# Reordering the prologue of a graph layer: one scale step for all nodes, statistics first, rows scaled by VectorE

### What does this kernel compute?

```python
deg = max(segment_sum(1, dst), 1)
h = relu(layernorm(x))
f = project_in(h) * attr / sqrt(deg)      # two 64x64 matrices, scalars and vectors
m = project_res(h) * attr
ew = silu(edge_attr_10 @ W1) @ W2          # 256 weights for each edge
msg = products(ew, f[src], edge_attr_4)    # gathered rows, six groups of 64
mid = segment_sum(msg, dst) / sqrt(deg)
x + c_s * m + c_x * project_out(mid) * attr
```

### What does the change do?

The statistics of all 25 tiles are computed ahead of the first scaled row, with one square root and one scale step instead of two. ScalarE normalises all tiles (a ring of six buffers) and copies the transposes before it; it scales only tiles 13, 16, 19 and 22, where it had every third. TensorE warms up on an identity in two passes of four 32-column strips, without waiting for the projection weights, and its transposes and projections are interleaved anew. The preparation of w2 moves ahead of the degrees, the first two loads of edge features move ahead in the queue, and the stores of the table and of the edge features interchange places.

```diff
-        def scaled_by_act(t):
-            return t % 3 == 1
+        ACT_TILES = (13, 16, 19, 22)
...
             store_el(0, 2, lo_ready_el)
+            sp.wait_ge(el_stored[0], 16 * PARTS)
+            sp.wait_ge(w2_ready, 1)
+            load_el(0, 0)
+            load_el(0, 1)
             store_el(1, 1, mid_cast)
             store_el(2, 0, hi_cast)
             store_el(1, 2, lo_ready_el)
+            store_table(0)
             store_el(2, 1, mid_cast)
...
-            store_table(0)
+            store_table(1)
+            store_table(2)
+            store_el(2, 2, lo_ready_el)
             store_el(3, 0, hi_cast)
-            store_el(2, 2, lo_ready_el)
-            store_table(1)
-            store_el(3, 1, mid_cast)
-            store_table(2)
-            store_el(4, 0, hi_cast)
             store_table(3)
             store_table(4)
+            store_el(3, 1, mid_cast)
             store_el(3, 2, lo_ready_el)
+            store_el(4, 0, hi_cast)
             store_el(4, 1, mid_cast)
             store_el(4, 2, lo_ready_el)
...
             zero(0)
+            pool.wait_ge(near_ready, 1)
+            zero(1)
+            zero(2)
             rest(0)
-            zero(1)
+            zero(3)
             low(0)
             rest(1)
-            zero(2)
-            low(1)
-            zero(3)
             pool.wait_ge(deg_mm, 1)
             nc.gpsimd.memset(sel[:, :, :, SELS - 1, :], 0.0).then_inc(filled, 1)
+            low(1)
...
+            def warm_strips(n):
+                for k in range(4 * n):
+                    nc.tensor.matmul(bank[5][k % 4 * 32:k % 4 * 32 + 32, 0:P], ident[:, k % 4 * 32:k % 4 * 32 + 32], ident[:, :],
+                                     start=True, stop=True)
+
-            pe.wait_ge(blocks_in, 16)
             pe.wait_ge(consts, 6)
-            keep_warm(WARM)
-
+            warm_strips(2)
             pe.wait_ge(near_ready, 1)
...
-            for pair in range(3):
+            for pair in range(2):
                 transposes(pair)
...
-            for pair in range(3, 8):
+            for pair in range(2, 6):
                 transposes(pair)
+            pe.wait_ge(blocks_in, 16)
             for t in range(4):
                 project_in(t)
-            transposes(8)
-            transposes(9)
-            for t in range(4, 8):
-                project_in(t)
+            for pair in range(6, 10):
+                transposes(pair)
             for pair in range(10, 13):
+                project_in(2 * pair - 16)
+                project_in(2 * pair - 15)
                 transposes(pair)
-                project_in(pair - 2)
-            for t in range(11, NT):
+            for t in range(10, NT):
                 project_in(t)
...
             def scale(t):
                 act.wait_ge(proj_done, t + 1)
-                act.wait_ge(cfr_ready, 1 if t < X_CHUNKS[3] else 2)
+                act.wait_ge(cfr_ready, 1)
...
+            high(0)
+            for t in range(6):
+                normalise(t)
+            transposed(0)
+            transposed(1)
+            middle(0)
             high(1)
+            for t in range(6, 12):
+                normalise(t)
+            transposed(2)
+            for k in range(6, 12):
+                normalise(2 * k)
+                normalise(2 * k + 1)
+                transposed(k - 3)
+                if k == 7:
+                    middle(1)
+                    act.wait_ge(deg_ready, 1)
+                    nc.scalar.activation(sdeg[:, :], deg[:, :], ACT.Sqrt).then_inc(sdeg_ready, 1)
+                elif k == 9:
+                    high(2)
+            normalise(24)
             act.wait_ge(vars_ready, 1)
+            nc.scalar.activation(std[:, :], mean_var[:, :, 1], ACT.Sqrt).then_inc(std_ready, 1)
+            transposed(9)
             middle(2)
+            transposed(10)
+            transposed(11)
+            transposed(12)
             high(3)
+            scale(13)
             middle(3)
             scale(16)
             scale(19)
+            high(4)
+            scale(22)
             middle(4)
...
-            variances(0, X_CHUNKS[3])
             moments(3)
+            moments(4)
+            variances(0, NT)
             degree_scales(sdeg_ready)
-            scales(1, 0, X_CHUNKS[3])
-            scale(0)
-            scale(2)
-            scale(3)
-            moments(4)
-            variances(X_CHUNKS[3], NT)
-            scale(5)
-            scale(6)
-            scales(2, X_CHUNKS[3], NT)
+            scales(1, 0, NT)
+            for t in range(8):
+                scale(t)
             for t in range(8, NT):
-                if not scaled_by_act(t):
+                if t not in ACT_TILES:
                     scale(t)
```

More of the change, by code:

```diff
@@ L33 @@
 T_CHUNKS = (0, 7, 13, 19, 23, NT)
-WARM, WARM_END = 7, 3
+WARM_END = 3
 NBLK = 4
@@ L247, in proj_ps @@
             return bank[2 + n % 4][:, 0:WIDTH]
-        def scaled_by_act(t):
-            return t % 3 == 1
+        ACT_TILES = (13, 16, 19, 22)
         def wait_scaled(eng, t):
[L254 to L257, removed]
+            by_act = sum(a <= t for a in ACT_TILES)
+            if by_act:
+                eng.wait_ge(f_by_act, by_act)
+            eng.wait_ge(f_by_dve, t + 1 - by_act)
         def el_cols(k):
@@ L292, in _ @@
                     sp.dma_start(w1_stack[row:row + BASIS, :], w1_parts[:, j, :]).then_inc(w1_moved, 16)
[L293 to L300, removed]
             t_v = table.rearrange("(t p) f -> p t f", p=P)
@@ L304, in store_table @@
                 tiles = slice(T_CHUNKS[c], T_CHUNKS[c + 1])
-                last = T_CHUNKS[c + 1] - 1
-                for t in range(last - 2, last + 1):
-                    wait_scaled(sp, t)
+                wait_scaled(sp, T_CHUNKS[c + 1] - 1)
                 sp.dma_start(t_v[:, tiles, :], f_rows[:, tiles, :]).then_inc(table_out, 16)
-            store_table(0)
-            store_el(3, 0, hi_cast)
-            store_el(2, 2, lo_ready_el)
-            store_table(1)
-            store_el(3, 1, mid_cast)
-            store_table(2)
-            store_el(4, 0, hi_cast)
[L317 to L321, removed]
             rows_v = el_parts.rearrange("s r e -> r s e")
@@ L331, in load_el @@
                 load_rows(el[:, h % 2, :], s, h * HALF * P, HALF * P, el_ready[h % 2])
+            store_el(0, 0, hi_cast)
+            store_el(0, 1, mid_cast)
+            store_el(1, 0, hi_cast)
+            store_el(0, 2, lo_ready_el)
+            sp.wait_ge(el_stored[0], 16 * PARTS)
+            sp.wait_ge(w2_ready, 1)
+            load_el(0, 0)
+            load_el(0, 1)
+            store_el(1, 1, mid_cast)
+            store_el(2, 0, hi_cast)
+            store_el(1, 2, lo_ready_el)
+            store_table(0)
+            store_el(2, 1, mid_cast)
+            store_table(1)
+            store_table(2)
+            store_el(2, 2, lo_ready_el)
+            store_el(3, 0, hi_cast)
+            store_table(3)
+            store_table(4)
+            store_el(3, 1, mid_cast)
+            store_el(3, 2, lo_ready_el)
+            store_el(4, 0, hi_cast)
+            store_el(4, 1, mid_cast)
+            store_el(4, 2, lo_ready_el)
             fl = flagged(sp)
-            sp.wait_ge(w2_ready, 1)
             with sp.If(fl == 0):
[L336 to L339, removed]
+                for h in range(2, 4):
+                    sp.wait_ge(hid_mm, 2 * h - 2)
                     load_el(0, h)
@@ L349, in _ @@
                     sp.wait_ge(el_stored[k], 16 * PARTS)
+                for b in range(2):
+                    sp.wait_ge(el_ready[b], 16 * PARTS)
                 sp.wait_ge(g_scaled, NT)
@@ L687, in zero, with normalise @@
                 nc.scalar.activation(acc_flat[:, a:b], ones[:, 0:1].broadcast_to([P, b - a]), ACT.Copy, scale=0.0).then_inc(zeroed_a, 1)
[L689 to L695, removed]
+            def normalise(t):
+                act.wait_ge(means_ready, sum(x <= t for x in X_CHUNKS))
+                if t >= RING:
+                    act.wait_ge(trans_done, (t - RING) // 2 + 1)
+                nc.scalar.activation(normed[:, t % RING, :], x_sb[:, t, :], ACT.Relu, bias=neg_mean[:, t:t + 1],
+                                     scale=1.0).then_inc(normed_ready, 1)
             def transposed(pair):
@@ L724, in _ @@
                 zero(n * step, n * step + step)
-            normalise(0)
             high(0)
-            for pair in range(3):
-                transposed(pair)
-            high(1)
[L730 to L737, removed]
-            act.wait_ge(vars_ready, 1)
@@ L739, in _ @@
[L739 to L743, removed]
+            for t in range(6):
[3 more added lines that the diff above has]
+            middle(0)
+            high(1)
+            for t in range(6, 12):
[11 more added lines that the diff above has]
+                    high(2)
@@ L744, in _ @@
+            normalise(24)
+            act.wait_ge(vars_ready, 1)
```

(46 more changed lines are left out.)

### Where does the old version spend its time?

One profiled execution on the slowest core, in us unless ns is written; L12 is line 12 of the kernel. 1 busy time (PEld: TensorE's weight loads), 2 busy tenths in 40 slices (PEclk: granted clock), 3 DMA queues, 4 the chain that ended last, 5 costly groups with the idle time before them and its releaser, 6 DMA issues.

```text
span 631.2 us, 17287 instructions
## 1 busy us (share of the span) xinstructions
PE 579.1 (92%) x4048; PEld 526.2 (83%) x4048; DVE 493.8 (78%) x1787; ACT 427.0 (68%) x1420; POOL 434.6 (69%) x450
## 2 busy tenths in 40 slices
PE   6879799999999999999999999999999999999888
PEld 5768699998888888988888888888888888898787
DVE  5769688988788788887787878878888888788625
ACT  6772977777777677777777777777776777777500
POOL 3734777777777777777777777777777777777400
PEclk9779899999999999999999999999999999999979
DMA  9647444344344444444343434443434444443264
GB/s 299 230 129 252 124 131 125 113 128 123 113 126 116 124 115 128 118 119 123 117 126 113 124 115 123 114 127 113 128 113 125 114 129 120 119 128 102 66 149 166
DMA packets 44953, 83.14 MB, mean 132 GB/s; under 512 B 10454, under 2 KB 25530, under 8 KB 44930
## 3 DMA queue, kind: packets, MB, share of 16 engines
q0 software_dynamic: 19968, 54.55, 30.1%
q1 hardware_dynamic: 24144, 26.87, 13.5%
q10 hardware_dynamic: 818, 1.46, 0.9%
HBM read 71.44 MB, written 9.75 MB: 129 GB/s over the span
## 4 chain that ended last, share of the span: by engine, by line
PE 25%; POOL 21%; DMA 20%; issue 15%; DVE 10%; ACT 4%; DVEq 2%; ACTq 1%; SPq 0%
POOL arena L446 21%; DMA arena<-table,src_i 18%; PE bank L602 9%; PE bank L587 7%; DVE arena L1041 3%; ACT arena L783 2%; PE bank L664 2%; PE bank L671 2%; DVE room L1031 2%; PE bank L519 1%; ACT room L777 1%; PE bank L499 1%; DMA blocks<-in_blocks 1%; DVE neg_mean L889 1%; DMA el_parts<-arena 1%
## 5 line engine op out<-in xcount | busy, mean ns | idle before, releaser
L446 POOL DMA_INDIRECT arena<-table,src_i x416 | 406.4, 977 | 131.2 <-issue 101.5
L783 ACT ACTIVATE arena<-arena,y_sb 128x64 f32<-128x64 f32 x1248 | 340.2, 337 | 138.7 <-DMA arena<-table,src_i 135.7
L602 PEld LDWEIGHTS bank<-sel,room 128*128 128x128 f32 x2496 | 311.7, 192 | 12.5 <-DVE room L1031 2.0
L602 PE MATMUL bank<-sel,room 128*128 128x96 f32 x2496 | 307.1, 273 | 1.8 <-DVE room L1031 1.8
L587 PE MATMUL bank<-w,room 100*128 100x256 f32 x832 | 225.7, 394 | 31.7 <-ACT room L777 31.0
L587 PEld LDWEIGHTS bank<-w,room 100*128 100x128 f32 x832 | 144.6, 191 | 67.7 <-DVE room L1031 30.0
L1017 DVE TENSOR_TENSOR arena<-arena 128x128 f32<-128x128 f32 x208 | 60.9, 293 | 80.1 <-ACT arena L783 56.7
L1027 DVE TENSOR_TENSOR room<-bank,arena 128x384 f32<-128x384 f32 x208 | 114.6, 551 | 0.0
L1041 DVE TENSOR_TENSOR arena<-arena,bank 128x96 f32 x416 | 102.8, 247 | 14.6 <-PE bank L602 12.8
L1020 DVE TENSOR_TENSOR room<-bank,arena 128x256 f32<-128x256 f32 x208 | 86.8, 417 | 0.0
L777 ACT ACTIVATE room<-bank 100x512 f32<-100x512 f32 x104 | 60.0, 578 | 4.7 <-PE bank L573 4.7
(11 more groups left out here) (94 smaller groups left out, 241.4 us busy)
## 6 DMA issues: line engine op xcount, KB each, us to landing
el<-el_parts SPq DMA_DIRECT2D x156, 60.0 KB
arena<-table,src_i POOLq DMA_INDIRECT x416, 2.8
out_nodes<-room SPq DMA_DIRECT2D x25, 128.0 KB, 1.7
el_parts<-arena SPq DMA_DIRECT2D x9, 240.0 KB, 3.0
x_sb<-in_x SPq DMA_DIRECT2D x2, 768.0 KB, 7.8
table<-arena SPq DMA_DIRECT2D x2, 768.0 KB, 3.7
el_sb<-in_el SPq DMA_DIRECT2D x3, 480.0 KB, 8.7
x_sb<-in_x SPq DMA_DIRECT2D x2, 512.0 KB, 10.6
```

The lines of the kernel that those rows point to most:

```text
L446: nc.gpsimd.indirect_dma_start(g_rows[:, t % SLOTS, :], None, table[:, :], bass.IndirectOffsetOnAxis(src_i[:, t:t + 1], 0)).then_inc(gathe ...
L602: last = nc.tensor.matmul(msg_ps[q % 2][:, tt, g:g + SELS, :], pr[:, block * MUL:block * MUL + P], s, start=True, stop=True)
L783: last = nc.scalar.activation(out[:, m, :], g_rows[:, slot, (1 + m) * MUL:(2 + m) * MUL], ACT.Copy, scale=y(1 + m))
```

### How fast was the old version?

| | |
|---|---|
| median of 3 runs | 632.43 us (632.22 to 635.15) |
| the profiled execution | 633.02 us, span 631.2 us |
| PE busy | 579.1 us (92%) |
| VectorE, ScalarE, GpSimd busy | 493.8, 427.0, 434.6 us |
| TensorE busy in 0 to 60 us | 46.1 us, mean granted clock 0.86 |
| GpSimd's gathers | 416, from 59.4 to 591.3 us |

### Did it help?

Slower: a run takes 1.4% more time than it did.

The changed kernel takes 641.74 us (median; 640.94 to 642.99) against 632.89 us of the kernel before. The ratio is 1.0135, 95% interval 1.0104 to 1.0166: slower by some 8.5 us, where 5.5 us of gain were forecast. The profiled execution has a span of 640.1 us against 631.2.

A forecast was written before the change was run, and what follows sets the result against it. GpSimd's first gather was taken to bound the kernel, with a 532 us train and about 40 us after it. Last row at 48 to 50, gather at 52 to 55, gain likeliest 5.5 us: 627.0 us, range 623.5 to 630.5.

The forecast's parts named there:

- the end follows the first gather: End of kernel: a microsecond gained on the table is one gained at the end, if other engines start in time.
- the train's length stays: GpSimd's 416 gathers: 1.28 us apart, hardly ever held up by a later engine, a train of 532 us.
- degrees and transposes move up by 4 us: Prologue: warm-up no longer waits for the weights' transfer, so degree counts and transposes start up to 4 us sooner.
- The scale step: Single scale step: ScalarE's work from 14.54 us on makes about 34 us, with waits for TensorE 36 to 38.
- The step that failed in its mechanism: After the scale step: VectorE scales 21 rows at about 0.43 us, 11 to 12 us with checks; last row at 48 to 50.
- priced at a microsecond: Store queue: fourth edge-feature store queues behind table stores, ScalarE's last row behind that; may cost a microsecond, within the range.
- The rival named in the prediction: TensorE stays slow: 25 tiles at 0.77 us, train starts at 61, about 634 us; no chance of its own given.

### Why was the prediction wrong?

The main cause: the change holds all 25 rows of the table back to one late scale step, and its order of the stores then hangs the last of them, and GpSimd's own way to the gathers, on a store of edge features that queues behind those late rows. The first gather, which starts a train of about 532 us, came at 65.60 us instead of 59.40, and the time rose from 632.89 to 641.74 us. Putting one scale step alone into the kernel before moved the first gather to 61.54 us and the time to 638.41 us (ratio 1.0060, 1.0038 to 1.0082). In the changed kernel, storing the last part of the third edge piece ahead of the second table piece took the gather from 65.60 to 63.27 us; GpSimd's old order on top took it to 62.14 (by faster rows, not by an earlier scale step, so this part is not shown to be GpSimd's); the split step on top of that to 59.56, with 635.06 us (ratio 1.0020, 0.9998 to 1.0043).

Point by point:

- That the end follows the first gather was right: it accounts for 6.2 of the 8.9 us by which the span grew. That the train's length stays was not: it grew by 3.5 us.
- The prediction let degrees and transposes move up by 4 us because TensorE's warm-up no longer waits for the weights. The counts did start 4.2 us sooner, but lasted 5.71 instead of 3.44 us, and the memsets, which the change moved to the same moment, and a subtraction ahead of the third held VectorE for over 5 us: a 104x4 operation took 3.32 us instead of 0.17, a 128x6 one 2.68. The Trainium skill says under "SBUF: two separate sides" of its page "SBUF — State Buffer" that an operation of VectorE in a 2-port mode and one of GpSimd take a shared port pair as an exclusive lock, and whichever starts first has it for the whole instruction; this trace agrees in that those two operations ended with GpSimd's, while no run shows in which mode they ran. The prediction did not look at GpSimd's order at all. It cost little in the end: putting that order back alone left the time at 641.61 us.
- The scale step was forecast at 36 to 38 us and came at 41.5, the largest single miss of the sum. ScalarE's own work up to it was about right (18.1 us, where the prediction had some 19.5), and so were its waits (2.6 us). The start was wrong: the first normalised row came at 20.10 us and not at 14.54, above all because the memsets held VectorE; the changed order also puts a cast ahead of that row, which waited for the first edge piece until 16.2 us. With GpSimd's old order the row came at 16.78 us and the step at 39.8, since ScalarE then waited longer for TensorE's transposes.
- The step that failed in its mechanism: the prediction let the last row follow the scale step by VectorE's own 0.43 us for a row, 11 to 12 us for 21 rows, last row at 48 to 50 us. From the step's end to VectorE's last row it took 14.9 us (41.52 to 56.37). VectorE's own work in it was right, 12.1 us with the window checks; what the prediction put at nothing is that VectorE waits for TensorE's projections, 2.5 us here. Only four projections fit the PSUM banks ahead of the step; the others, and the transposes of the last five tiles, all come behind it. TensorE was busy for 1.9 of the 4 us from 36 to 40, and from 40 to 44 us the granted clock was 0.50, the lower of its two levels (1.2 GHz). The lines of the changed kernel, first TensorE's wait for the first scaled row, then two stretches of 4 us with the busy time (and number) of TensorE's matmuls and weight loads, VectorE, ScalarE and GpSimd, the granted clock, and share and GB/s of the DMA engines:

```profile
42.41 2.05 PE L500 MATMUL bank<-blocks,room 128*128 128x128 f32 x8 [2.25 <-DVE arena L916]
40.00:44.00 4.00, 1.75 (x8) 1.62 (x8) 2.71 (x8) 2.26 (x5) 1.67 (x1) 0.50 0.03 10
44.00:48.00 4.00, 4.00 (x32) 4.00 (x31) 2.26 (x6) 1.25 (x3) 0.34 (x1) 0.81 0.17 57
```

- The five profiles with the changed order of TensorE and one scale step go with this: from the end of the step to VectorE's last row it took 14.7 and 14.9 us where the granted clock from 44 to 48 us was 0.89 and 0.81, and 16.2 to 16.3 us where it was 0.50 to 0.67, with VectorE busy for 12.1 us in each. So a step that came 1.7 us sooner with GpSimd's old order gained only 0.3 us at that row. The kernel before had a slow stretch at the same time (0.62 and 0.53 from 40 to 48 us), but had scaled seven rows before its second step. That the single step costs by itself is shown by the run with one step alone in the kernel before: the step ended 3.5 us sooner than the second one had, and the last row came 2.1 us later.
- That a store of edge features would queue behind table stores and hold ScalarE's last row was seen and priced at a microsecond; the prediction named the fourth store, and it was the last part of the third piece. It held tile 22 for 3.4 us beyond VectorE's last row (59.77 against 56.37), and GpSimd's last subtractions too, which the prediction had missed: with tile 22 alone put ahead of the waiting cast, the first gather still came at 65.06 us.
- The rival named in the prediction, TensorE staying slow behind the late scale step, has its place in this: it forecast 634 us by a gather at 61 us. It left out the stores.

Stays open: the gathers' train was 2.4 to 4.4 us longer in the profiles of all seven other kernels (534.3 to 536.3 us) than in the one profile of the kernel before (531.9), also where the loop began at the same time (first gather at 59.56 us, train 535.0). In all eight, the train less the gathers' own busy time is 125.5 or 125.6 us, so the growth lies in single gathers that take longer. Why they do was not tested, and one profile for each kernel does not tell how much of it is chance. Also open is why the degree counts were slower, and what GpSimd's order is worth beside the other two parts.

### What carries over to other kernels?

One step for all in place of two saves an instruction or two, but it serialises: whatever was done between the steps now stands behind the later one, and the buffers (here four PSUM banks) decide how little can be prepared ahead. When stores of two streams share an in-order queue, follow each wait on a store back through every engine's own order; an instruction that waits for it holds all behind it, on more than one engine. The worth of a stage is read at the transfer that ends it (here the table's last store): its landing took 4.3 to 6.0 us in these profiles, so a row that is ready sooner does not always start the gathers sooner by as much.

### What did the runs show of the hardware?

While a GpSimd memset of 128x1924 (1.70 us) ran, small VectorE operations from SBUF to SBUF were held to its end: in the changed kernel a 104x4 one took 3.32 us instead of 0.17 beside two such memsets. GpSimd's subtractions did the same. In the changed kernel with the earlier store, GpSimd's old order and two scale steps, one stood right between the first scale step and the first row, which came at 38.52 us, by an estimate from the operation's 0.17 us elsewhere (in the kernel before, at 34.25 us) 1.7 us late:

```profile
36.61 1.87 DVE L901 SCALAR_TENSOR_TENSOR c_m<-a,rstd 128x16 f32<-128x16 f32 x1
36.44 2.01 POOL L408 TENSOR_TENSOR el_sb<-el_sb,arena 128x960 f32<-128x960 f32 x1 [0.39 <-ACT arena L710]
```

A memset did not hold the batch statistics: in the kernel before, six of them took 2.05 us from 19.49 us while a memset ran from 19.09 to 20.79, and 2.04 without one.

Some gathers take longer on GpSimd (1.0 to 1.34 us instead of 0.95): 55 of 416 in the kernel before, 74 in the changed one. By start and end in the trace, 41 of those 74 ran beside VectorE's 128x384 multiplication of the selection (L975 there), but only 11 of the other 342; in the kernel before it was 31 of 55 and 21 of 361. The two go together; that one makes the other was not tested.
